# Second visits of block rows 0 and 1 read from a whole-row copy of the matrix, and group h0 moved to the head of the order

**Profile.** One profiled execution on the slowest core, in us unless ns is written; L12 is line 12 of the kernel. 1 busy time (PEld: TensorE's weight loads), 2 busy tenths in 40 slices (PEclk: granted clock), 3 DMA queues, 4 the chain that ended last, 5 costly groups with the idle time before them and its releaser, 6 DMA issues.

```text
span 888.4 us, 14438 instructions
## 1 busy us (share of the span) xinstructions
PE 868.6 (98%) x5972; PEld 584.4 (66%) x5972; DVE 560.2 (63%) x1207; ACT 45.1 (5%) x132; POOL 1.4 (0%) x11
## 2 busy tenths in 40 slices
PE   5999999999999999999999999999999999999998
PEld 5654567665667554464668666787878778878753
DVE  5655334123153657667677676878778898788724
ACT  3000000000000000000000000000000000000000
POOL 0000000000000000000000000000000000000000
PEclk9899999999999999999999999999999999999999
DMA  9999999999999999999999999999999999999993
GB/s 376 419 419 421 420 421 421 420 421 422 420 421 421 421 421 421 417 421 420 413 420 417 420 418 417 414 417 406 418 412 412 396 410 417 420 421 416 416 417 142
DMA packets 56146, 363.79 MB, mean 409 GB/s; under 512 B 6033, under 2 KB 6289, under 8 KB 15505
## 3 DMA queue, kind: packets, MB, share of 16 engines
q1 hardware_dynamic: 55920, 362.83, 99.1%
q10 hardware_dynamic: 160, 0.03, 0.0%
HBM read 360.74 MB, written 2.10 MB: 408 GB/s over the span
## 4 chain that ended last, share of the span: by engine, by line
PE 81%; DMA 15%; DVE 3%; issue 1%; ACT 0%; SPq 0%; DVEq 0%; ACTq 0%
PE banks L837 32%; PE banks L854 19%; DMA blocks<-in_adj 14%; PE row_sums L810 11%; PE banks L831 7%; PE row_sums L860 6%; PE row_sums L818 6%; DMA x<-in_x 1%; DVE acc L591 0%; DVE mixed L582 0%; PE banks L960 0%; PE banks L927 0%; PE row_sums L927 0%; PE banks L981 0%; DVE quarters L673 0%
## 5 line engine op out<-in xcount | busy, mean ns | idle before, releaser
L837 PE MATMUL banks<-blocks,features 128*64 128x512 f32 (+2 forms) x1720 | 356.4, 506 | 4.8 <-DMA blocks<-in_adj 4.8
L837 PEld LDWEIGHTS banks<-blocks,features 128*64 128x64 f32 x1720 | 180.3, 137 | 117.9 <-issue 70.3
L810 PE MATMUL row_sums<-blocks,features 128*64 128x512 f32 x856 | 216.1, 593 | 0.6 <-DMA blocks<-in_adj 0.6
L711 DVE TENSOR_TENSOR acc<-acc,banks 128x512 f32<-128x512 f32 (+1 forms) x106 | 72.7, 686 | 171.4 <-PE banks L837 157.0
L854 PE MATMUL banks<-quarters,mixed 128*64 128x256 f32 x664 | 157.6, 379 | 0.1
L810 PEld LDWEIGHTS row_sums<-blocks,features 128*64 128x64 f32 x856 | 99.5, 137 | 76.3 <-issue 36.3
L854 PEld LDWEIGHTS banks<-quarters,mixed 128*64 128x64 f32 x664 | 90.5, 137 | 18.1 <-DVE quarters L679 0.6
L831 PE MATMUL banks<-blocks,features 128*64 128x512 f32 x280 | 90.0, 592 | 0.3 <-DVE features L645 0.3
L854 PE MATMUL banks<-quarters,features 128*64 128x256 f32 x332 | 85.3, 379 | 0.0
L860 PE MATMUL row_sums<-blocks,mixed 128*64 128x256 f32 x332 | 85.3, 379 | 0.0
L854 PE MATMUL banks<-blocks,features 128*64 128x256 f32 x332 | 85.2, 379 | 0.0
(11 more groups left out here) (62 smaller groups left out, 537.9 us busy)
## 6 DMA issues: line engine op xcount, KB each, us to landing
blocks<-in_adj SPq DMA_DIRECT2D x256, 1024.0 KB, 15.9
blocks<-in_left SPq DMA_DIRECT2D x42, 1024.0 KB, 25.4
blocks<-in_top SPq DMA_DIRECT2D x27, 1024.0 KB, 25.5
blocks<-in_left SPq DMA_DIRECT2D x26, 512.0 KB, 14.9
x<-in_x SPq DMA_DIRECT2D x2, 1024.0 KB, 7.0
acc<-in_u SPq DMA_DIRECT2D x2, 1024.0 KB, 9.1
out<-x SPq DMA_DIRECT2D x7, 256.0 KB, 2.6
blocks<-in_top SPq DMA_DIRECT2D x2, 768.0 KB, 25.2
```

The source lines that it names most:

```text
L711: nc.vector.tensor_tensor(mine, mine, banks[at, q.bank, :], ALU.add).then_inc(sum_added, 1)
L810: return nc.tensor.matmul(row_sums[at, t.unit % 2, nodes], features[:, tile_of(k, j), 0:D], tile, start=start, stop=last and t.n == unit_l ...
L837: done = nc.tensor.matmul(banks[at, t.sum.bank, nodes], features[:, tile_of(t.k, j), D:2 * D], tile, start=t.n == t.sum.first and j == t.t ...
```

**Timings so far.**

| | before |
|---|---|
| median of 3 runs | 890.52 us (890.24 to 890.54) |
| the profiled execution's own time | 890.25 us |
| its span in the trace | 888.4 us |
| TensorE matmul (PE) busy | 868.6 us, 98% |
| VectorE (DVE) busy | 560.2 us, 63% |
| bytes moved by DMA | 363.79 MB, mean 409 GB/s |
| DMA packets | 56146, of them 15505 under 8 KB |
| L837, layer 2 matmuls | 1720 records, 356.4 us |

**Reference program.**

```python
h = relu(layernorm(x))                 # rows of 64
keep = (u >= 0.1)
x = x + adj @ (h * keep / 0.9)         # layer 1
h = relu(layernorm(x))
x = x + (adj @ (h @ W) + b)            # layer 2
```

**Change tried.** A third layout of the matrix now holds all 256 blocks in whole rows of 512 nodes. Every block of `r0.*` is loaded from it in one transfer with 8 KB in a row for each partition; before, a block of row 0 took two transfers (pieces of 2 KB and 4 KB) and one of row 1 a transfer with pieces of 4 KB. Layer 2 of those blocks is then four matmuls of 512 nodes a block, where row 0 had twelve (128, 128 and 256 nodes, four times) and row 1 eight of 256. The last item, which is computed in two halves of 256 nodes, has no split pieces left. And `h0`, which needs the first two of the eight pairs of x rows, comes ahead of `h4`, `h8` and `h12`; it was fourth.

```diff
@@ ORDER
-h4 h8 h12 h0 i4 i8 t0 t1 t2 t3 t4 t5 i12 i0 ...
+h0 h4 h8 h12 i4 i8 t0 t1 t2 t3 t4 t5 i12 i0 ...
@@ class Load
-        self.transfers = 2 if kind == "again" and i == 0 else 1
@@ plan
-        count[load.slot] += load.transfers
+        count[load.slot] += 1
@@ block.sync
                     to, of = blocks[:, slot, at:], of[AT[i][load.part] + k, :, at:]
-                elif i == 0:
-                    at, n = 2 * P * TILES, GROUP[0][0]
-                    to = blocks[:, slot, 0:at].rearrange("p (h c) -> p h c", h=2)
-                    of = left_0[0:AT[0][2]].rearrange("(h a) p (b c) -> a b p h c", h=2, b=n)[k // n, k % n]
-                    sp.dma_start(to, of).then_inc(block_arrived[slot], 16)
-                    n = GROUP[0][2]
-                    to, of = blocks[:, slot, at:], left_0[AT[0][2] + k // n, :, k % n * at:(k % n + 1) * at]
-                elif i == 1:
-                    n = GROUP[1][0]
-                    to = blocks[:, slot, :].rearrange("p (h c) -> p h c", h=2)
-                    of = left_1.rearrange("(h a) p (b c) -> a b p h c", h=2, b=n)[k // n, k % n]
                 else:
-                    n = len(SPLIT)
-                    to, of = blocks[:, slot, :], adj[(i - n) * (BLOCKS - n) + k - n, :, :]
+                    to, of = blocks[:, slot, :], adj[i * BLOCKS + k, :, :]
                 sp.dma_start(to, of).then_inc(block_arrived[slot], 16)
@@ pieces
-                if i >= len(SPLIT):
+                if loads[0].kind != "left":
                     return [(slice(0, BLK), blocks[:, loads[0].slot, j * BLK:(j + 1) * BLK])]
@@ multiply_last
-                        for nodes, tile in pieces(last.operands[half], last.k, j):
-                            if nodes.stop - nodes.start == BLK:
-                                nodes, tile = nodes_of(part), tile[:, nodes_of(part)]
-                            elif not nodes_of(part).start <= nodes.start < nodes_of(part).stop:
-                                continue
...
+                        (_, tile), = pieces(last.operands[half], last.k, j)
...
@@ kernel
-    blocks = np.ascontiguousarray(blocks[len(SPLIT):, len(SPLIT):]).reshape(-1, P, TILES * BLK)
+    blocks = np.ascontiguousarray(blocks).reshape(BLOCKS * BLOCKS, P, TILES * BLK)
```

More of the change, by code:

```diff
@@ L37 @@
 ORDER = """
-h4 h8 h12 h0 i4 i8 t0 t1 t2 t3 t4 t5 i12 i0 t6 t7 j14 j12 u0 u1 u2 u3 j10 j8 j6 u4 j4 j2 u5 j0 u6 u7 k4 v0 v1 v2
+h0 h4 h8 h12 i4 i8 t0 t1 t2 t3 t4 t5 i12 i0 t6 t7 j14 j12 u0 u1 u2 u3 j10 j8 j6 u4 j4 j2 u5 j0 u6 u7 k4 v0 v1 v2
 v3 k6 k8 v4 k10 k12 k14 k2 k0 v5 v6 v7 m0.4 w1 l6 w2 l8 w3 l10 w4 l12 l14 w5 l2 l0 w6 w7 o2.6 p0.1 x1 o2.7 o2.8
@@ L793, in pieces @@
                     wide = len(tiles) * P
[L794 to L797, removed]
+                    at = (k % GROUP[i][part] * TILES + j) * wide
                     nodes = slice(tiles.start * P, tiles.stop * P)
-                    found.append((nodes, blocks[:, load.slot, at:at + wide]))
+                    found.append((nodes, blocks[:, loads[part].slot, at:at + wide]))
                 return found
@@ L954, in multiply_last @@
                     for half in range(2):
-                        for nodes, tile in pieces(last.operands[half], last.k, j):
-                            if nodes.stop - nodes.start == BLK:
-                                nodes, tile = nodes_of(part), tile[:, nodes_of(part)]
-                            elif not nodes_of(part).start <= nodes.start < nodes_of(part).stop:
-                                continue
[L960 to L963, removed]
+                        (_, tile), = pieces(last.operands[half], last.k, j)
+                        done = nc.tensor.matmul(banks[half * D:(half + 1) * D, last_bank(part), nodes_of(part)],
+                                                features[:, tile_of(last.k, j), D:2 * D], tile[:, nodes_of(part)],
+                                                start=j == 0, stop=j == TILES - 1)
                 done.then_inc(last_summed, 1)
```

**Forecast.** DMA and PE were both near their limits, with PE binding behind about 507 us. Eleven pairs' missing cuts gave 3.1 us, the last item and h0 first zero, transfers mostly hidden: 890.5 - 3.1 = 887.4 us, range 885.2 to 889.6 us.

**After the run.** The edit hardly moved the run time (-0.22%).

The changed kernel takes 888.41 us (median of 12 runs, 888.1 to 888.62), the kernel before, on the same chip, 890.33 us (12 runs, 890.14 to 890.54). The ratio is 0.9978, 95% interval 0.9971 to 0.9986: 1.92 us less.

What follows compares the result with a forecast made beforehand.

Steps and rivals of the forecast that it cites:

- the missing cuts shorten each pair of rows 0 and 1 on PE: Layer 2 matmuls on PE: each split costs 0.25 to 0.36 us, so eleven pairs give 2.7 to 4.0 us.
- eleven pairs count: Behind about 507 us PE savings count; all twelve changed items lie at or behind about 485 us, eleven counted in full.
- the cheaper transfers are mostly hidden: DMA dips between 460 and 840 us, about 6 us of transfer: mostly hidden as PE binds, but keep DMA from limiting again.
- h0 first is worth nothing: Start of kernel: PE can start some 4 us earlier, but this ends in later waits for blocks; counted as zero.
- the last item gains nothing: End of kernel: the twelfth changed item, starting on PE at 880.13 us, counted as nothing.
- the bigger copy in DRAM might be read slower: Remaining 380 us: DRAM read rate 1% lower eats the gain, ending near 891.5 us; chance of slower 0.06.

**Why the prediction was right in its direction and range, and 1.2 us too high in its gain.**

The main cause of the measured 1.92 us is that two limits take turns along the kernel, and the change eased both. Up to 507 us the time is set by when blocks land, and cheaper transfers bring the block that ends the last wait for DMA in the kernel before from 507.24 to 506.40 us, 0.84 us (0.77 us as a mean over three traces with the old transfers and five with the new ones). Behind it PE is the limit: seven pairs without cuts give 1.19 us and the last item 0.07 us, and 0.17 us are lost again at one item (s14.3) that comes to wait for VectorE, which makes the other 1.1 us. With the transfers changed alone the kernel took 889.25 us, with the matmuls alone 889.46 us, with both, but without the new order, 888.30 us; the kernel before took 890.31 us beside them.

**That the missing cuts shorten each pair of rows 0 and 1 on PE: right, and mis-sized.** The prediction put down 3.1 us for eleven pairs and took 0.25 to 0.36 us a pair from the chain of waits. Measured are 0.30, 0.28, 0.04, 0.18, 0.28, 0.04, 0.18, 0.29, 0.18, 0.18 and 0.04 us, 1.99 us for the eleven, 0.18 us on average. The estimate took 6.81 us, a piece of the chain of waits of the kernel before (714.52 us on), as the length of two whole pairs; the same stretch is 6.87 us after. A piece of the chain begins where the piece ahead of it lets go, and can be short by the overlap: nine pairs at 3.405 us are 30.65 us, where nine whole pairs took 30.90 us, and this 0.25 us was half of what the prediction put down to two splits. It also took the one dearest pair (7.17 us) as an upper end for all.

**That eleven pairs count: this step failed.** The prediction saw that DMA binds up to 507 us, placed all twelve changed items at or behind about 485 us, and counted eleven pairs in full. The first of them runs at 371 us: four of the pairs (named as in ORDER, r0.5, r0.6, r0.4, r0.7, 0.80 us together) end at 375, 456, 459 and 503 us, ahead of that point. With the old cuts back in just these four the kernel took 888.17 us, against 888.30 us without any: they are worth nothing here. Seven pairs, 1.19 us, were the term of PE.

**That the cheaper transfers are mostly hidden: wrong.** The prediction looked for their worth in the stretch where PE binds and at the last item, and there they are hidden. It overlooked that they start earlier, as it had placed the items too late: loads of these pairs are issued from 346 us on, some 25 us ahead of use, and all that lands by 507 us is on the path. With the transfers alone 1.06 us were won; in the trace 0.85 us of it stand at the one item (r4.8) whose blocks land there, and 0.26 us ahead of it. By the packet times (2 KB 88.0 ns, 4 KB 164.4 ns, 8 KB 315.1 ns), the eight of the 24 changed blocks that come ahead of it should save a third of the 4.4 us that all of them save, about 1.5 us (an estimate); why only 0.8 us of this shows in the landing is open. The other part of the step held: they keep DMA from becoming the limit again. With the old transfers and whole matmuls, PE lost 0.6 us to a block at 606 us that the kernel before had not waited for; with the old transfers in the late pairs only, the kernel took 888.73 us, 0.43 us more.

The two errors went opposite ways, 0.80 us too much and about 0.8 us too little. That they cancel is luck, and the forecast fell into its range with two wrong steps. What is left of the miss is the size of a cut: eleven pairs at 0.18 us instead of 0.28 us, 1.1 us.

**That h0 first is worth nothing: right.** With the new order alone the kernel took 890.33 us against 890.31 us; the whole change without it took 888.30 us, with it 888.41 us in another set of runs. With the order alone PE starts its first block 2.9 us earlier (the prediction had some 4 us), and nothing of it is left at 31 us, after 6.8 us at half clock. In the trace of the changed kernel, at full clock, the first four items end 1.78 us earlier, and m2.6, which waits for a block at 217.7 us, ends where it did, as the prediction said.

**That the last item gains nothing: nearly right**, its matmuls end 5.01 us behind the item ahead of it before and 4.94 us after, 0.07 us less.

**That the bigger copy in DRAM might be read slower: it is not.** Packets of 8 KB took 315.1 ns on average before and 314.9 ns after. (1% of the remaining 380 us is 3.8 us, so this case came to 891.2 us and not 891.5 us.)

**What to carry to other kernels.**

Where two engines are both near full, list the places where the one really waits for the other, in order of time, and credit a saving only from its own place to the next such wait: what PE saves ahead of a wait for DMA is lost in it, and what DMA saves counts up to the last such wait and no further, until a faster PE makes a new one. Place a transfer where it is issued and lands, not where its data is used. And check the releaser named for a wait against the second latest event: here one that ended 0.06 us later than the true one took its name. The other check is the distance from the landing to the end of the item: 3.80 us in every trace, with a wait in the view or without one.

**What the runs showed of the hardware.**

Packets that differ in size differ in cost for each byte. In the trace of before a packet of 8 KB took 315.1 ns, one of 4 KB 164.4 ns and one of 2 KB 88.0 ns, 6.9 ns above a half and 9.2 ns above a quarter of the first. The change replaced 3072 packets of 2 KB and 4608 of 4 KB by 3072 of 8 KB. By the sums of packet times over the 16 engines this is 17.0 and 47.4 us less and 60.0 us more, 4.4 us in all, for the same 25 MB; the last block landed 2.5 us earlier. The Trainium skill (DMA: Bandwidth & Descriptors, "Why small descriptors are slow (HBM only)") tells of a fixed overhead of about 3 cycles for each packet; the trace agrees that there is a fixed part, and here it still shows at 4 KB. If a packet takes a fixed time and one for each byte, the 6.9 ns are half of the fixed part and the 9.2 ns three quarters of it, which makes it 12 to 14 ns (an estimate from these three means).

A block whose landing PE waits for costs more than the wait that the view shows. A pair whose blocks are there takes 3.43 us; one that has to wait ends 3.80 us behind the landing of its last block, and so did r4.8 in all eight traces, with landings from 506.13 to 507.24 us. In the kernel with the matmuls alone the view has 0.35 us of wait at r4.10, and the item took 4.01 us, 0.58 us more than before.

Cuts between matmuls are nearly free within a stream and cost at its ends. The matmul records of r0.5 before show a repeat of 0.868 us for each of its four tiles; whole pairs take 3.43 us for four, 0.858 us a tile. So the cut stream itself loses 0.04 us a pair, and that is all that r0.4, r0.9 and r0.14 lost. The rest, 0.14 to 0.26 us in the other eight, stands at the ends of a pair: in r0.5 three records of 128 nodes go to one half of the array before the other half gets its first, and at the other end the last records of 256 nodes run on that other half alone. What spares three of the pairs this loss is not shown. The timeline of PE has the pair r0.5 as one line, before:

```profile
371.40 3.91 PE L837 MATMUL banks<-blocks,features 128*64 128x128 f32 x40
```

and after:

```profile
371.44 3.60 PE L821 MATMUL banks<-blocks,features 128*64 128x512 f32 x16
```

24 records fewer for 0.3 us. The Trainium skill (TensorEngine Tiling (Array Packing), "Key Properties") says that different tiles can load weights and multiply in parallel; the trace agrees, as records of 592 ns in the two halves start 7 to 8 ns apart in r0.5 after. That the lag between the halves is the cause of the loss at the ends was read from the records and not tested by a run of its own.
